# Cross attention with the maximum as ScalarE's bias and the row sum as its accumulated output

## The chip, the cores and the metric

The kernel runs on all eight cores of one Trainium2 chip. Each core takes four of the 32 sequences and has a copy of every weight; the cores exchange nothing. The metric is device time in microseconds (us) of the slowest core. A core has five engines with a queue of their own: TensorE (PE in the rows; PEld is its weight load), VectorE (DVE), ScalarE (ACT), GpSimd (POOL) and SyncE (SP), whose queue here issues all transfers.

## The reference, cut to what matters

The program is two blocks on x of shape (32, 256, 256): a cross attention and a local-attention network of two layers, then an attention with a convolution over its scores and a last gated network. The change concerns the first part alone:

```python
q = split_heads(layernorm(x) @ Wq.T + bq)        # 16 heads of 16
k = split_heads(ctx @ Wk.T + bk)                 # ctx: 77 rows for each sequence
v = split_heads(ctx @ Wv.T + bv)
scores = einsum('bhqd,bhkd->bhqk', q, k) / sqrt(16)
scores = where(mask == 0, -1e9, scores)
probs = softmax(scores, axis=-1)                 # over the 77 keys
x = x + merge_heads(einsum('bhqk,bhkd->bhqd', probs, v)) @ Wo.T + bo
```

## The kernel before

A core works through its four sequences in two steps (`UNROLL = 2`) of two sequences each, that is four tiles of 128 rows a step. Each step runs the cross attention, the two local layers, the convolved attention and the last network, one after the other; a few beginnings of the next step are interleaved with the end of the one before. The program writes out every engine's queue in order by hand; engines meet only at semaphores, whose names end in `_ready`.

The cross attention goes through `CROSS`, 16 units a step: each is one tile of 128 queries and four heads, so its scores are 128 rows of 4 x 77 = 308 columns. A unit passes these stations. TensorE makes the scores (`cross_scores`, L646). DVE adds the mask out of the bank into `E1` (L1810) and takes each row's negated maximum per head into `mx1` (L1812), which gives `e1_ready`. POOL adds the negated maximum to the 308 columns (`less_maximum`, L2243; `less1_ready`). ACT takes the exponential of all 308 columns in one instruction (L1305; `p1_ready`). DVE sums each head's 77 columns (L1889; `sum1_ready`), waits for that, and takes the reciprocals (L1891; `rs1_ready`). POOL multiplies by them (L2280; `pn1_ready`). TensorE transposes the four heads (L694), ACT copies the result out of the bank (`turned`, L1276), and TensorE multiplies with the values, for two units together (L709).

`E1`, `mx1`, `sums` and `rsums` have `E1R` = 6 places. The loops are skewed. At index u DVE handles the mask and maximum of unit u and the sum of unit u − 2; POOL the maximum of unit u and the multiplication of u − 2; ACT the exponential of u and the copy of u − 3; TensorE the scores of u + 5 and the transposes of u. Between them lie, in the first step only, four casts of the local layer's weights on ACT (L1245, at u = 7 to 10) and four subtractions for their low parts on DVE (L1906). For both steps, behind unit 13's reciprocal, DVE adds the first sequence's result to x and takes its moments (L1878, L1738), and POOL raises the variance to its power (L2237).

For the second step, the scores, mask and maximum of the first four units (`EARLY` = 4) are issued at the end of the first step; POOL subtracts their maximum there too. Their exponentials are the first that ACT does in the second step.

The local attention and the convolved attention use another form of softmax: `exponentials` (L1270) issues one exponential per head with `mx` as a bias of one value a row. Their maxima come from a DVE instruction with an accumulated output (L1924).

Of the kernel before, what the change touches and what calls it, by code (L numbers as in the profile page):

```python
# [16 lines left out]
P = 128  # L17
# [4 lines left out]
C = 77  # L22
# [70 lines left out]
def bass_cross_local_conv_mix_kernel(nc, a, out):  # L93

    with ExitStack() as ctx:
# [236 lines left out]
        def signal(name, count=1, by=1):  # L332
            s = sem(name)
            per_step[s], given[s] = (count, by), 0
            return s

        def due(s, it, n):

            count, by = per_step[s]
            return it * (count * by) + (n + 1) * by  # L340
# [74 lines left out]
        sm_masked = signal("sm_masked", NSM)  # L415
        rz_ready = signal("rz_ready", DEPTH * NT * 2 + NT)
        e1_ready, p1_ready, pt1_ready = signal("e1_ready", len(CROSS)), signal("p1_ready", len(CROSS)), signal("pt1_ready", len(CROSS))
        less1_ready, sum1_ready = signal("less1_ready", len(CROSS)), signal("sum1_ready", len(CROSS))
        e2_ready, p2_ready, pt2_ready = signal("e2_ready", DEPTH * len(LOCAL)), signal("p2_ready", DEPTH * len(LOCAL)), signal("pt2_ready", DEPTH * len(LOCAL))
        e3_ready, p3_ready, pt3_ready = signal("e3_ready", len(CONV)), signal("p3_ready", len(CONV)), signal("pt3_ready", len(CONV))  # L420

# [57 lines left out]
        def wide(ap, shape, axis):  # L479
            return ap.unsqueeze(axis).broadcast_to(shape)  # L480
# [736 lines left out]
        def _(act):  # L1217
# [5 lines left out]
            for s in range(UNROLL):  # L1223
# [77 lines left out]
                    ahead(ACT.Exp)  # L1301
                for u in range(len(CROSS) + 3):
                    if u < len(CROSS):
                        act.wait_ge(less1_ready, due(less1_ready, it, u))
                        f(E1[:, u % E1R, :], E1[:, u % E1R, :], ACT.Exp).then_inc(p1_ready, 1)  # L1305
                    if u >= 3:
                        turned(u - 3, ("t1", u - 3), C, pt1_ready)
                    if u == MID1 + 4:
                        if s == 0:
                            act.wait_ge(rows_zero, 16)  # L1310
                        features(1, 0)
                    if s == 0 and MID1 - 1 <= u < MID1 - 1 + len(QKV_PIECES):
                        weight_high(QKV_PIECES[u - (MID1 - 1)], "qkv", 0, qkv_high)
# [257 lines left out]
        def _(dve):  # L1571
# [25 lines left out]
            for s in range(UNROLL):  # L1597
# [251 lines left out]
                def cross_rows(u):  # L1849
                    return E1[:, u % E1R, :].rearrange("p (g n) -> p g n", g=4)  # L1850
# [32 lines left out]
                for u in range(len(CROSS) + 2):  # L1883
                    if u < len(CROSS) and u >= (EARLY if s else 2):
                        cross_softmax(u)
                    if u >= 2:
                        w = u - 2
                        dve.wait_ge(p1_ready, due(p1_ready, it, w))
                        v.tensor_reduce(sums[:, w % E1R, :], cross_rows(w), AX_X, ALU.add).then_inc(sum1_ready, 1)  # L1889
                        dve.wait_ge(sum1_ready, due(sum1_ready, it, w))  # L1890
                        v.reciprocal(rsums[:, w % E1R, :], sums[:, w % E1R, :]).then_inc(rs1_ready, 1)  # L1891
                    if u == MID1 + 4:
                        if s == 0:
                            dve.wait_ge(rows_zero, 16)
                        features(1, 0)
                    if u == MID1 + 7:
                        add_cross(0)
                        moments(1, 0, halves_of(x))
                    if u == MID1 + 9:
                        normalised(1, 0, whole_of(x), y)  # L1900
                    if s == 0 and MID1 + 1 <= u < MID1 + 1 + len(QKV_PIECES):

                        n = u - (MID1 + 1)
                        name, rows, cols = QKV_PIECES[n]
                        dve.wait_ge(qkv_high, n + 1)
                        tt(LOW[name][:, rows, cols], RAW[name][:, rows, cols], HIGH[name][:, rows, cols].bitcast(F32), ALU.subtract).then_inc(qkv_low0, 1)  # L1906
# [312 lines left out]
        def _(pool):  # L2219
# [11 lines left out]
            for s in range(UNROLL):  # L2231
# [4 lines left out]
                    r = rstd[:, 2 * bb:2 * bb + 2]  # L2236
                    g.tensor_tensor(r, r, half[:, 0:2], ALU.pow).then_inc(rstd_ready, 1)  # L2237

                def less_maximum(it, u):

                    pool.wait_ge(e1_ready, due(e1_ready, it, u))
                    e = E1[:, u % E1R, :].rearrange("p (g n) -> p g n", g=4)
                    g.tensor_tensor(e, e, wide(mx1[:, u % E1R, :], [P, 4, C], 2), ALU.add).then_inc(less1_ready, 1)  # L2243

                def weight_low(piece, high, n, done):


# [23 lines left out]
                    last.then_inc(rot_set, 1)  # L2271

                for u in range(len(CROSS) + 2):
                    if u < len(CROSS) and (s == 0 or u >= EARLY):
                        less_maximum(it, u)
                    if u >= 2:
                        w = u - 2
                        pool.wait_ge(rs1_ready, due(rs1_ready, it, w))
                        e = E1[:, w % E1R, :].rearrange("p (g n) -> p g n", g=4)
                        g.tensor_tensor(e, e, wide(rsums[:, w % E1R, :], [P, 4, C], 2), ALU.mult).then_inc(pn1_ready, 1)  # L2280
                    if u == MID1 + 7:
                        scale(1, 0)
# [63 lines left out]
                scale(5, 0)  # L2346
                g.memset(V1[0:C], 0.0).then_inc(v1_zero, 1)
                scale(5, 1)
                if s < UNROLL - 1:
                    for n in range(EARLY):  # L2350
                        less_maximum(it + 1, n)


        @block.sync
# [196 lines left out]
```

## Time and profile before

| | us |
|---|---|
| median of 2 runs (782.85 to 783.34) | 783.09 |
| profiled execution, its own time | 782.42 |
| span of its slowest core, core 5 | 780.6 |
| span of its fastest core, core 3 | 769.9 |
| PE busy in the span | 709.0 (91%) |
| DVE busy | 542.1 (69%) |
| ACT busy | 441.5 (57%) |
| POOL busy | 418.0 (54%) |

The span goes from the first to the last instruction of the slowest core; the execution's own time is 1.8 us more. An engine is busy while one of its instructions runs, waits left out. Matmuls are pipelined and their ends are modelled, so a TensorE that is always busy is not at its peak; its granted clock (1.00 is 2.4 GHz, 0.50 is 1.2 GHz) stands beside it in the table by stretch. Instructions of one engine overlap a little, so what counts for an engine that is never idle is the time from one start to the next.

### The profile page before, as it was taken

How to read it: one execution, taken by the hardware profiler on the slowest of the kernel's cores; microseconds unless marked ns; L12 is line 12 of the kernel's file. 1: busy time of each engine (PE TensorE's matmuls, PEld its weight loads, DVE VectorE, ACT ScalarE, POOL GpSimd, SP SyncE). 2: the span in 40 equal slices, each digit the busy share in tenths (PEclk: the TensorE clock that was granted, in tenths of full speed). 3: DMA queues.
4: the chain of work that ended last, by engine and by line, in shares of the span. 5: the costliest groups of instructions: out<-in, count | busy, mean ns of one | idle time of the engine just before them, and what ended most of it. 6: DMA issues, size and time to landing. Idle time of an engine off the chain costs nothing.

```text
span 780.6 us, 14978 instructions; the slowest of 8 cores (769.9 to 780.6 us)
## 1 busy us (share of the span) xinstructions
PE 709.0 (91%) x5252; PEld 597.2 (77%) x5252; DVE 542.1 (69%) x1653; ACT 441.5 (57%) x993; POOL 418.0 (54%) x459
## 2 busy tenths in 40 slices
PE   8888898888989889999998988999899999999986
PEld 6566786766779878887876766989778988887855
DVE  3979765849656776876769887673875567676645
ACT  1644874434846544765655547855487445676662
POOL 4767652619524465766505756535853238776600
PEclk9999999979999999999999999999999999999979
DMA  6940204031202067995200002000400124875300
GB/s 144 274 98 0 82 1 82 1 99 44 81 2 77 1 148 155 234 213 121 51 0 28 2 0 82 2 1 2 141 2 17 40 81 102 205 142 126 70 1 27
DMA packets 72354, 58.16 MB, mean 75 GB/s; under 512 B 7368, under 2 KB 70232, under 8 KB 72280
## 3 DMA queue, kind: packets, MB, share of 16 engines
q1 hardware_dynamic: 72280, 57.21, 29.9%
q8 instruction: 42, 0.69, 0.4%
q14 instruction: 32, 0.26, 0.1%
HBM read 49.59 MB, written 7.61 MB: 73 GB/s over the span
## 4 chain that ended last, share of the span: by engine, by line
PE 30%; DVE 11%; issue 6%; ACT 5%; POOL 3%; POOLq 0%; DVEq 0%; ACTq 0%
PE bank L1127 10%; PE bank L1140 2%; ACT e_cols L1270 2%; PE bank L566 2%; PE bank L978 1%; PE bank L597 1%; PE bank L1103 1%; PE bank L1064 1%; PE bank L905 1%; DVE h_cols L1945 1%; PE bank L1131 1%; PE bank L881 1%; PE bank L727 1%; DVE xn L1753 1%; PE bank L962 1%
## 5 line engine op out<-in xcount | busy, mean ns | idle before, releaser
L1127 PE MATMUL bank<-qk_cols,o_cols 128*128 128x129 f32 x1024 | 130.1, 280 | 4.2 <-DVE mx L2146 3.6
L1127 PEld LDWEIGHTS bank<-qk_cols,o_cols 128*128 128x128 f32 x1024 | 121.1, 193 | 9.6 <-issue 4.6
L2337 POOL TENSOR_TENSOR o_cols<-h_cols 128x256 f32<-128x256 f32 x128 | 77.3, 625 | 77.4 <-PE bank L1131 54.7
L1270 ACT ACTIVATE e_cols<-e_cols,mx 128x256 f32<-128x256 f32 (+1 forms) x256 | 108.0, 481 | 11.2 <-DVE mx L1924 9.4
L1276 ACT COPY e_cols<-bank 128x512 f32<-128x512 f32 (+1 forms) x144 | 83.7, 582 | 50.3 <-PE bank L1140 17.7
L2317 POOL TENSOR_TENSOR h_parts<-h_cols,o_parts 128x256 fp32r<-128x256 f32 x48 | 36.3, 765 | 75.6 <-ACT o_parts L1422 75.4
L2138 DVE TENSOR_TENSOR e_cols<-bank,third 128x512 f32<-128x512 f32 x64 | 44.2, 690 | 41.9 <-ACT third L1508 41.9
L2299 POOL TENSOR_TENSOR h_cols<-h_cols,rotl 128x512 f32<-128x512 f32 x32 | 55.7, 1741 | 30.1 <-DVE h_cols L1945 30.1
L485 POOL TENSOR_TENSOR o_cols<-h_cols 128x512 f32<-128x512 f32 x62 | 71.2, 1148 | 0.0
L2250 POOL TENSOR_TENSOR low_w<-raw_w,high_w 128x1408 fp32r<-128x1408 f32 (+1 forms) x16 | 40.3, 2521 | 31.2 <-ACT high_w L1245 31.2
L2237 POOL TENSOR_TENSOR rstd<-rstd,half 128x2 f32<-128x2 f32 x20 | 14.0, 702 | 79.1 <-DVE rstd L1746 79.1
L1507 ACT COPY third<-bank 128x256 f32<-128x256 f32 x64 | 23.9, 373 | 52.4 <-PE bank L1127 51.8
L2099 DVE TENSOR_TENSOR h_cols<-bank,keepT 128x512 f32<-128x512 f32 x64 | 44.0, 689 | 12.6 <-PE bank L1064 8.8
L978 PEld LDWEIGHTS bank<-V,e_cols 128*128 128x128 f32 x384 | 46.4, 191 | 4.5 <-issue 2.6
L978 PE MATMUL bank<-V,e_cols 128*128 128x65 f32 x384 | 49.7, 274 | 0.0
L1416 ACT ACTIVATE h_cols<-bank,w_b 128x256 f32<-128x256 f32 (+1 forms) x48 | 22.8, 475 | 47.2 <-PE bank L600 46.9
L2146 DVE CUSTOM_DVE_ANT_0 e_cols<-e_cols,bank 128x256 f32<-128x256 f32 x128 | 48.5, 416 | 0.0
L597 PE MATMUL bank<-F_high,low_w 128*128 128x256 f32 x176 | 46.8, 288 | 0.0
L597 PE MATMUL bank<-F_high,high_w 128*128 128x256 f32 x176 | 45.7, 281 | 0.0
L2018 DVE SCALAR_TENSOR_TENSOR h_cols<-bank,w_b,h_cols 128x256 f32<-128x256 f32 (+1 forms) x48 | 22.7, 479 | 30.0 <-ACT h_cols L1416 29.8
L1140 PE MATMUL bank<-w_ident,e_cols 128*128 128x128 f32 x256 | 39.4, 277 | 1.3 <-ACT e_cols L1276 1.3
L581 PE MATMUL bank<-high_qkv,F_high 128*128 128x512 f32 x96 | 40.5, 422 | 0.0
(294 smaller groups left out, 1908.2 us busy)
## 6 DMA issues: line engine op xcount, KB each, us to landing
qk_cols<-tap_rows SPq DMA_DIRECT2D x64, 260.0 KB, 4.7
raw_qkv<-in_L_ffn_wqkv SPq DMA_DIRECT2D x8, 768.0 KB, 6.4
raw_w<-in_w1p SPq DMA_DIRECT2D x32, 176.0 KB, 5.0
key_parts<-qk_parts SPq DMA_DIRECT2D x16, 256.0 KB, 6.0
qk_parts<-query_parts SPq DMA_DIRECT2D x26, 128.0 KB, 3.6
qk_parts<-key_parts SPq DMA_DIRECT2D x26, 128.0 KB, 3.8
raw_w<-in_w2p SPq DMA_DIRECT2D x24, 128.0 KB, 4.3
raw_wo<-in_L_ffn_wo SPq DMA_DIRECT2D x16, 128.0 KB, 3.7
```

What stands on the lines that cost most here:

```text
L485: return op(S4[:, u % DR, 0:4:3].rearrange("p e j q -> p j q e"), kept[:, :, 0:T].rearrange("p j (q e) -> p j q e", e=2), kept[:, :, 2:T + ...
L597: mm(out, w["w1"][:, k, cols], F_high[:, k, bb, 1:T + 1], start=k == 0 and w is LOW, stop=False)
L978: last = mm(zs[h // 4][:, (h % 4) * (HD2 + 1):(h % 4 + 1) * (HD2 + 1)], PT[:, (u - 1) % PR, blk * P:(blk + 1) * P], V2[:, kt, h, :], start ...
L1127: last = mm(b[:, lo:lo + P + 1], S4[:, (u + 1) % DR, n, jt, :], band[:, (u + 1) % BR, n, jt:jt + P + 1][:, ::-1], start=j == 0 and jt == 0 ...
L1140: last = tp(b[:, (jt * 2 + i2) * P:(jt * 2 + i2 + 1) * P], E[:, (u - 1) % ER, i2 * T + jt * P:i2 * T + (jt + 1) * P], ident[:])
L1270: last = f(e, e, ACT.Exp, bias=mx[:, u % ER, g:g + 1], scale=sign)
L1276: copy(PT[0:rows, u % PR, :], bank_of(key)[0:rows, :]).then_inc(probs_turned, 1)
L2099: tt(S0[:, n % SR, :, 1:T + 1], b[:, :].rearrange("p (j i) -> p j i", j=2), keepT[:], ALU.mult).then_inc(s0_ready, 1)
L2138: tt(e, wide(bank_of(("c3m", n))[:, 0:T], [P, 2, T], 1), third[:], ALU.add).then_inc(pq_ready, 1)
L2146: last = v.tensor_tensor_reduce(e[:, i, :], e[:, i, :], bank_of(("c3o", n))[:, i * T:(i + 1) * T], 1.0, HUGE, ALU.add, ALU.min, mx[:, n % ...
L2299: g.tensor_tensor(b4, q4, wide(sines, [P, H2, 2, HD2 // 2], 1), ALU.mult).then_inc(qb_ready, 1)
L2337: last = g.tensor_tensor(S4[:, u % DR, n], after, middle, op)
```

## The change

ACT no longer takes one exponential of 308 columns, but four of 77, one for each head. Each has that head's negated maximum as bias, and writes the sum of its results into `sums` as an accumulated output. ACT waits for DVE's maximum itself, and from unit 6 on also for the reciprocal of the unit six before, whose place in `sums` it overwrites. DVE's sum and its wait, POOL's subtraction, the four early subtractions and the two semaphores between them are gone.

```diff
-        less1_ready, sum1_ready = signal("less1_ready", len(CROSS)), signal("sum1_ready", len(CROSS))
...
                     if u < len(CROSS):
-                        act.wait_ge(less1_ready, due(less1_ready, it, u))
-                        f(E1[:, u % E1R, :], E1[:, u % E1R, :], ACT.Exp).then_inc(p1_ready, 1)
+                        act.wait_ge(e1_ready, due(e1_ready, it, u))
+                        if u >= E1R:
+                            act.wait_ge(rs1_ready, due(rs1_ready, it, u - E1R))
+                        for i in range(4):
+                            e = E1[:, u % E1R, i * C:(i + 1) * C]
+                            last = f(e, e, ACT.Exp, bias=mx1[:, u % E1R, i:i + 1], accum_out=sums[:, u % E1R, i:i + 1])
+                        last.then_inc(p1_ready, 1)
...
                         dve.wait_ge(p1_ready, due(p1_ready, it, w))
-                        v.tensor_reduce(sums[:, w % E1R, :], cross_rows(w), AX_X, ALU.add).then_inc(sum1_ready, 1)
-                        dve.wait_ge(sum1_ready, due(sum1_ready, it, w))
                         v.reciprocal(rsums[:, w % E1R, :], sums[:, w % E1R, :]).then_inc(rs1_ready, 1)
...
-                def less_maximum(it, u):
-
-                    pool.wait_ge(e1_ready, due(e1_ready, it, u))
-                    e = E1[:, u % E1R, :].rearrange("p (g n) -> p g n", g=4)
-                    g.tensor_tensor(e, e, wide(mx1[:, u % E1R, :], [P, 4, C], 2), ALU.add).then_inc(less1_ready, 1)
...
-                    if u < len(CROSS) and (s == 0 or u >= EARLY):
-                        less_maximum(it, u)
...
-                if s < UNROLL - 1:
-                    for n in range(EARLY):
-                        less_maximum(it + 1, n)
```

## Rows read from the trace of the kernel before

**Rows 1.** Stretches: from:to, length, busy PE PEld DVE ACT POOL, clock, DMA, GB/s.
```profile
20.00:25.00 5.00, 2.61 (x11) 1.32 (x9) 4.83 (x15) 1.38 (x3) 2.80 (x5) 0.99 1.00 329
25.00:30.00 5.00, 5.00 (x33) 3.88 (x34) 4.76 (x15) 3.12 (x6) 4.66 (x7) 0.67 0.92 237
35.00:40.00 5.00, 3.58 (x38) 2.11 (x30) 4.86 (x11) 3.74 (x8) 4.17 (x5) 1.00 0.91 233
...
430.00:435.00 5.00, 5.00 (x56) 3.63 (x55) 4.79 (x14) 3.71 (x8) 4.38 (x8) 1.00 0.01 3
```

**Rows 2.** Order of time: start, length, engine, line, operation; DVE in one unit.
```profile
431.38 0.47 DVE L1812 TENSOR_REDUCE mx<-e_cols 128x4 f32<-128x308 f32 x1
...
431.78 0.46 DVE L1889 TENSOR_REDUCE sums<-e_cols 128x4 f32<-128x308 f32 x1
...
432.27 0.18 DVE L1891 RECIPROCAL rsums<-sums 128x4 f32<-128x4 f32 x1
...
432.37 0.45 DVE L1810 TENSOR_TENSOR e_cols<-bank,negm 128x308 f32<-128x308 f32 x1
...
432.85 0.47 DVE L1812 TENSOR_REDUCE mx<-e_cols 128x4 f32<-128x308 f32 x1
```

**Rows 3.** Order of time: PE and ACT in the same stretch.
```profile
430.69 0.66 PE L709 MATMUL bank<-e_cols,qk_cols 77*32 77x128 f32 x16
...
430.80 0.58 ACT L1276 COPY e_cols<-bank 77x512 f32<-77x512 f32 x1
...
431.28 0.46 ACT L1305 ACTIVATE e_cols<-e_cols 128x308 f32<-128x308 f32 x1
...
433.39 0.66 PE L709 MATMUL bank<-e_cols,qk_cols 77*32 77x128 f32 x16
```

**Rows 4.** Groups by line, 405 to 456 us: busy and mean ns, idle before.
```profile
L2243 POOL TENSOR_TENSOR e_cols<-e_cols,mx 128x308 f32<-128x308 f32 x16 | 11.2, 698 | 8.9 <-DVE mx L1812 7.9
```

**Rows 5.** Order of time: ACT in the first local attention, exponentials with bias.
```profile
100.48 1.28 ACT L1270 ACTIVATE e_cols<-e_cols,mx 128x128 f32<-128x128 f32 x4
...
103.16 0.91 ACT L1270 ACTIVATE e_cols<-e_cols,mx 128x256 f32<-128x256 f32 x2 [0.19 <-DVE mx L1924]
```

**Rows 6.** Order of time: ACT behind the second cross attention, a small instruction.
```profile
449.55 0.37 ACT L1256 CAST F_high<-bank 128x256 fp32r<-128x256 f32 x1 [0.85 <-PE bank L549]
449.82 0.20 ACT L1254 CAST F_high<-F 128x1 fp32r<-128x1 f32 x1
449.91 0.38 ACT L1256 CAST F_high<-bank 128x256 fp32r<-128x256 f32 x1
```

**Rows 7.** Order of time: DVE instructions with accumulated output, first local attention.
```profile
102.35 0.42 DVE L1924 CUSTOM_DVE_ANT_0 e_cols<-bank,w_causal 128x256 f32<-128x256 f32 x1
...
102.69 0.08 DVE L1924 DVE_READ_ACCUMULATOR2_ANT mx<- 128x1 f32 x1
102.69 0.42 DVE L1924 CUSTOM_DVE_ANT_0 e_cols<-bank,w_causal 128x256 f32<-128x256 f32 x1
```

**Rows 8.** Order of time: markers of the two cross attentions, first and second step.
```profile
22.93 0.47 DVE L1812 TENSOR_REDUCE mx<-e_cols 128x4 f32<-128x308 f32 x1
...
32.39 0.83 ACT L1245 CAST high_qkv<-raw_qkv 128x768 fp32r<-128x768 f32 x1
...
47.62 0.18 DVE L1891 RECIPROCAL rsums<-sums 128x4 f32<-128x4 f32 x1
...
55.22 0.66 PE L549 MATMUL bank<-w_ident,y 128*128 128x128 f32 x4
...
421.75 1.49 ACT L1305 ACTIVATE e_cols<-e_cols 128x308 f32<-128x308 f32 x4
...
441.50 0.18 DVE L1891 RECIPROCAL rsums<-sums 128x4 f32<-128x4 f32 x1
...
449.08 0.65 PE L549 MATMUL bank<-w_ident,y 128*128 128x128 f32 x4
```

**Rows 9.** Waits: who waited for whom, total, times, longest; a transfer behind the stage.
```profile
PEld bank L744 <- DMA qk_cols<-in_L_xattn_ctx_W: 3.3, 1, 3.3
```

## The prediction

> **What bounds the kernel now.** I first read the page: TensorE is busy 91% of the span and no other engine above 69%, so a change on VectorE (DVE), ScalarE (ACT) and GpSimd (POOL) can only pay or cost where TensorE waits for one of them. The change touches the cross attention alone. It runs twice on a core, once in each step, so the second view is the busy time by stretch, for where it lies: about 21 to 55 us and 421 to 449 us. In a settled stretch of the second one DVE is busy 4.79 of 5 us, POOL 4.38 and ACT 3.71 [rows 1]. TensorE also counts 5.00 there, but a busy TensorE may be a stretched one, so the third view is the order of time, unit by unit (a unit is four heads of one tile of 128 queries; 16 units per step).
>
> DVE starts a unit's maximum, 0.40 us later the sum of an earlier unit, 0.49 us later a reciprocal, 0.10 us later the next mask addition, and the next maximum 0.48 us after that: 1.47 us per unit without a gap [rows 2]. TensorE's sixteen products with the values, which come once in two units, are 2.70 us apart, so 1.35 us a unit while it catches up [rows 3]. POOL makes two passes of the same shape over the unit's rows, the subtraction at 0.70 us [rows 4]; taken alike, that is 1.40. ACT needs 0.46 for the exponential and 0.48 from a copy's start to the next start [rows 3], under 1.0. **DVE bounds the stage at 1.47, with POOL and TensorE close behind and ACT a half unit free.** Sixteen units of 1.47 are 23.5 us, and the stages' other time is start and tail.
>
> **The change, part by part.** All edits together go through one question: who bounds a unit afterwards.
>
> DVE loses the sum (0.49 us per unit [rows 2]) and its own wait between sum and reciprocal: 1.47 becomes 0.98. POOL loses one of two passes: 1.40 becomes 0.70 [rows 4]. TensorE stays at 1.35. The four early units of the second step also lose their subtraction on POOL, at the end of the first step; I cost that at nothing, since those exponentials were not issued until the step began anyway (ACT's first four there are back to back from 421.75 [rows 8]).
>
> ACT loses one exponential of 308 columns and gains four of 77 with a bias operand and an accumulated output. Without the accumulator the price is in the rows of the other attentions: four exponentials with bias of 128 columns take 1.28 us together, two of 256 columns 0.91 [rows 5]. ACT's instructions overlap by 0.10 us: a copy lasts 0.58 and the next starts after 0.48, a cast 0.37 and 0.27 [rows 3, 6]. So the starts are (1.28 − 0.10) / 4 = 0.295 us apart at 128 columns and (0.91 − 0.10) / 2 = 0.405 at 256: 0.86 ns a column. At 77 columns that is 0.295 − 51 × 0.86 ns = 0.25 us, and one alone lasts 0.35.
>
> The accumulated output is an operation that ACT does nowhere in this trace, so it is bounded. From below: DVE has such outputs, and there a row of its own for reading the accumulator, 0.08 us, lies wholly beside the next instruction: that one starts at the same instant, 0.34 us after an instruction that itself lasts 0.42 [rows 7]. So 0 is possible: p, the start-to-start time of one accumulated exponential, is 0.25. From above: a second instruction on ACT that waits for the first to end, and that the next waits for in turn. ACT's smallest instruction, 128x1, takes 0.20 us [rows 6]: p = 0.35 + 0.20 = 0.55. Nearest is that same row seen another way: between neighbours that don't need it, the 128x1 instruction holds the next one back only 0.09 us (449.82 to 449.91). I take p = 0.25 + 0.09 = 0.34, because it is ACT's own row, and because DVE's pair shows no waiting for an end either. **ACT's unit is then 4 × 0.34 + 0.48 = 1.84 us, and ACT takes DVE's place as the bound**, 0.37 above the old unit.
>
> The new wait (for the reciprocal of six units before, as the sums' buffer has six places) stands in front of ACT's whole queue. It costs nothing: that reciprocal follows its exponentials by some 0.2 us, and six ACT units, 11 us, pass before it is asked for. The wait for DVE's maximum is no bound either: DVE may run two units ahead of the reciprocals, and its unit is 0.98.
>
> Now the sum, from markers in the trace. Both stages end at the transposes of the first normalised tile (55.22 and 449.08), 7.6 us after the reciprocal of unit 13 (47.62 and 441.50) [rows 8]. Behind that reciprocal on DVE lie the residual and moments of the first sequence, and units 14 and 15 wait behind them. I keep the 7.6 us, and where p is over 0.34 add 8 (p − 0.34) for the eight exponentials that still follow.
>
> *Second step.* ACT begins at 421.75. Up to unit 13's end it issues 56 exponentials, ten copies of 0.48 and one feature copy of 0.27 [rows 3, 6], with 0.13 for the last end and the signal: 421.75 + 56p + 5.2. With p = 0.34 that is 446.0, the end 453.6 against 449.1: +4.5. With 0.25 −0.5, with 0.44 +10.9, with 0.55 +18.0.
>
> *First step.* The first two units start as DVE delivers, earlier by POOL's 0.7; then the values' bias additions hold DVE, and unit 2's maximum is out at 22.93 + 0.47 = 23.40 [rows 8]. From 23.45 ACT issues 48 exponentials, ten copies, the feature copy and four casts of weights at 0.83 − 0.10 = 0.73: 23.45 + 48p + 8.1, and 7.6 behind. With 0.34 the end is 55.5 against 55.2: +0.3. It is less than in the second step because DVE lost time here to four passes over the same weights, which its freed time now covers. With 0.25 −4.1, with 0.44 +5.9, with 0.55 +12.0.
>
> Together +4.8 us. The profiled execution took 782.4 us, of which the span is 780.6; the median of the runs is 783.1, 0.7 above it. I add to the median: 787.9. No work that follows a stage waits for something outside it long enough to hide 5 us: the largest wait for a transfer behind the first stage is one of 3.3 us [rows 9], for weights whose loading is released by the work before it, so it moves along.
>
> **Rivals.**
>
> *The accumulator is free (p = 0.25).* ACT's unit is 1.48, as long as DVE's was; the start and the weight passes give 4.6 us back: 778.5. DVE's rows [rows 7] speak for it; against it, that ACT's smallest instruction is never seen to cost nothing.
>
> *The read-out waits for the exponential's end, but overlaps the next (p = 0.35 + 0.09 = 0.44).* Unit 2.24, +16.8: 799.9, just past 2%. For it: a sum is complete only with the last column. Against it: DVE's read begins before its instruction's end [rows 7]. The Trainium skill, page "ScalarE: Activation LUTs", section "Rules for kernel authors", budgets an ACTIVATE with a per-partition bias at about 0.3 us plus 0.83 ns per element; with 0.09 for the accumulator that is 0.454 each, and by the same sum 801.6. The trace does not bear the budget out for plain exponentials [rows 5]: four of 128 columns took 1.28 us, where it gives 1.63.
>
> *Slower: the accumulator makes ACT serial (p = 0.55).* The place is ACT's queue, eight instructions per unit of which none overlaps the next; the unit is 2.68 and the sum +30.0: 813.1. It decides from p = 0.43 on, where the loss passes 2%. For it: no row shows ACT with two accumulated outputs in flight. Against it: no instruction pair of ACT in these rows is without overlap.
>
> *TensorE's clock falls.* TensorE would be busy 1.35 of 1.84, 73%. In 25 to 30 us its granted clock was 0.67, a mix of 1.2 and 2.4 GHz, after 5 us with 2.61 busy; but with 3.58 of 5 busy at 35 to 40 it stayed at 1.00 [rows 1]. If it sat at 1.2 GHz, a unit would be 2 × 1.35 = 2.70 us on TensorE, and 28 units 0.86 longer each: +24 on the forecast, 812.
>
> **How the numbers follow.** Chances: forecast 0.47, free accumulator 0.13, overlapped wait 0.22, serial 0.12, clock 0.06. The likeliest case gives 787.9. Its own range, p from 0.31 to 0.38, is 785 to 793. The range of 777 to 803 takes in the free end and the overlapped wait with 3 us beyond it; serial and clock, 0.18, are left out. Some 2% (15.7 us) is what a measurement here can tell from no change. Faster by that has no case (the best is −5): 0.01. Slower: about half of the overlapped wait, serial, clock: 0.30. Within: 0.69.
>
> **What would show it.** In the changed profile: ACT's cross exponentials as groups of four with a short read row behind each, starts 0.34 us apart; ACT near full in 430 to 435, DVE near 0.98 of 1.84, POOL 0.70; the sum and subtraction rows gone; TensorE waiting for ACT and the clock at 1.00 in the settled stretch; second stage longer by about 5 us and the first hardly. It is wrong if the starts are under 0.28 or over 0.42 apart, if ACT has gaps for DVE's maximum, or if the difference lies outside the two stages.

## The result and the profile after

The changed kernel takes 788.64 us (median) against 781.65 us for the kernel before on the same chip. The ratio is 1.0091, with a 95% interval of 1.0071 to 1.0111: 7.1 us slower, inside 2%. In some executions of either kernel one die or both are granted a lower clock and take longer; the ratios leave these out. The profiled execution has a span of 786.4 us on its slowest core, core 4, where the one before had 780.6.

The busy table of the page shows the work move as the diff says: DVE from 542.1 to 530.8 us, POOL from 418.0 to 393.9, ACT from 441.5 up to 469.9. These are its rows after:

```profile
PE 706.7 (90%) x5252; PEld 594.4 (76%) x5252; DVE 530.8 (67%) x1621; ACT 469.9 (60%) x1217; POOL 393.9 (50%) x427
```

ACT in order of time, second cross attention, from the first copy among the exponentials to the next one (start, length, engine, line, operation):

```profile
430.38 0.56 ACT L1275 COPY e_cols<-bank 77x512 f32<-77x512 f32 x1
430.85 0.36 ACT L1308 ACTIVATE e_cols<-e_cols,mx 128x77 f32<-128x77 f32 x1
431.11 0.18 ACT L1308 ACTIVATION_READ_ACCUMULATOR e_cols<-e_cols,mx 128x1 f32 x1
431.20 0.34 ACT L1308 ACTIVATE e_cols<-e_cols,mx 128x77 f32<-128x77 f32 x1
...
432.23 0.56 ACT L1275 COPY e_cols<-bank 77x512 f32<-77x512 f32 x1
```

Each accumulated exponential is two rows: the exponential, and 0.26 us later a row that reads the accumulator, with the next exponential 0.09 behind it. Exponentials start 0.35 us apart here (0.343 over a run of sixteen), and from copy to copy a unit is 1.85 us. DVE's unit was 1.47 [rows 2].

Busy time by stretch (from:to, length, busy PE PEld DVE ACT POOL, clock, DMA share, GB/s), after, core 4; the first, second and fourth row stand beside [rows 1]:

```profile
25.00:30.00 5.00, 2.82 (x27) 2.10 (x31) 3.86 (x13) 5.00 (x27) 2.78 (x5) 1.00 1.01 270
35.00:40.00 5.00, 3.95 (x36) 2.90 (x35) 3.31 (x7) 5.00 (x21) 1.40 (x2) 1.00 1.01 303
45.00:50.00 5.00, 4.25 (x26) 2.86 (x26) 3.09 (x10) 5.00 (x25) 2.06 (x3) 0.50 0.67 125
430.00:435.00 5.00, 4.44 (x27) 2.99 (x26) 2.40 (x8) 5.00 (x26) 2.04 (x4) 0.50 0.00 0
```

ACT is the engine that is always busy; DVE has fallen from 4.79 to 2.40 of 5 us in the settled stretch and POOL from 4.38 to 2.04. The last column but two, TensorE's granted clock, is at 0.50 in two of these stretches.

**Where the time went.** I measure each stage from its first exponential to the first transposes of the normalised tile, on all eight cores. Before, the first stage is 33.6 us and the second 27.1 to 27.3. After, the second is 32.9 to 33.3 on seven cores and 33.9 on one, in the mean 5.9 longer. The first is 35.9 to 37.7, in the mean 3.4 longer, of which 0.8 is only that its first exponential starts earlier: 0.04 us behind DVE's maximum, no longer 0.82 with POOL between. So the two stages cost 5.9 and 2.6 us. The remainder of a core's span is 709 to 720 us before and 706 to 716 after, in the mean 5.0 shorter after, of which 0.5 lies ahead of the first stage. With one profiled execution of each kernel the cause of the rest stays open, so 8.5 and the timed 7.1 agree only to within a few us.

### The profile page after: what moved, and what is told of

Same layout as the page of the kernel before. It is cut to its first block, busy times and chain, and to the rows that moved or that the text cites. A ratio compares the mean times of both kernels' runs of the same rounds, so it can differ in the third digit from the quotient of the medians.

```text
span 786.4 us, 15158 instructions; the slowest of 8 cores (776.2 to 786.4 us)
## 1 busy us (share of the span) xinstructions
PE 706.7 (90%) x5252; PEld 594.4 (76%) x5252; DVE 530.8 (67%) x1621; ACT 469.9 (60%) x1217; POOL 393.9 (50%) x427
## 4 chain that ended last, share of the span: by engine, by line
PE 29%; DVE 10%; ACT 8%; issue 6%; POOL 2%; POOLq 0%; DVEq 0%; ACTq 0%
PE bank L1126 10%; ACT e_cols L1308 2%; PE bank L1139 2%; PE bank L565 2%; ACT e_cols L1269 2%; PE bank L977 1%; DVE h_cols L1947 1%; PE bank L596 1%; PE bank L1102 1%; PE bank L610 1%; DVE ss L1936 1%; PE bank L1063 1%; ACT e_cols L1275 1%; PE bank L1130 1%; PE bank L880 1%
## 5 line engine op out<-in xcount | busy, mean ns | idle before, releaser
L1126 PEld LDWEIGHTS bank<-qk_cols,o_cols 128*128 128x128 f32 x1024 | 121.2, 193 | 10.4 <-issue 4.8
L1269 ACT ACTIVATE e_cols<-e_cols,mx 128x256 f32<-128x256 f32 (+1 forms) x256 | 107.6, 479 | 10.6 <-DVE mx L1926 9.4
L2311 POOL TENSOR_TENSOR h_parts<-h_cols,o_parts 128x256 fp32r<-128x256 f32 x48 | 36.3, 767 | 75.5 <-ACT o_parts L1426 75.3
L1308 ACT ACTIVATE e_cols<-e_cols,mx 128x77 f32<-128x77 f32 x128 | 44.5, 358 | 3.8 <-DVE mx L1816 3.8
```

The lines of the kernel that those rows point to most:

```text
L1126: last = mm(b[:, lo:lo + P + 1], S4[:, (u + 1) % DR, n, jt, :], band[:, (u + 1) % BR, n, jt:jt + P + 1][:, ::-1], start=j == 0 and jt == 0 ...
L1269: last = f(e, e, ACT.Exp, bias=mx[:, u % ER, g:g + 1], scale=sign)
L1308: last = f(e, e, ACT.Exp, bias=mx1[:, u % E1R, i:i + 1], accum_out=sums[:, u % E1R, i:i + 1])
```

## The experiments

**What one exponential costs: bias and accumulator apart.** Three kernels issue four exponentials of 77 columns: with the bias alone (DVE sums again), with the accumulator alone (POOL subtracts again), and with neither (DVE sums and POOL subtracts).

```diff
# bias alone
-    last = f(e, e, ACT.Exp, bias=mx1[...], accum_out=sums[...])
+    last = f(e, e, ACT.Exp, bias=mx1[...])
# accumulator alone, POOL subtracts
+    last = f(e, e, ACT.Exp, accum_out=sums[...])
# neither
+    last = f(e, e, ACT.Exp)
```

> Four exponentials of 77 columns with the maximum as bias, no accumulated output; DVE sums as before; POOL's subtraction is gone. Theory (each accumulator read-out adds 0.09 us to ACT's queue, and that makes ACT the bound): starts 0.25 us apart, ACT unit 4 x 0.25 + 0.48 = 1.48 us, DVE 1.47, so both stages are about as long as before: -2 to +1 us against the kernel before, a ratio of 0.997 to 1.001. Rival (splitting the exponential in four and its bias operand are the cost, the read-out hides): the ratio stays near 1.009.

> Four exponentials with accumulated output but no bias; POOL subtracts the maximum as before; DVE's sum is gone. Theory: the read-out costs 0.09 us again, an exponential without a bias operand starts the next after about 0.16, so 0.25 us together and an ACT unit of 1.48; POOL 1.40, TensorE 1.35, DVE 0.98. Second stage as before, first stage up to 4 us shorter, since DVE's passes over the weights no longer lie in its bound: ratio 0.994 to 1.000. Rival (an accumulated output costs more without a bias, or ACT can't overlap it): starts 0.34 us apart and more, ratio 1.009.

> The kernel before, with the one exponential of 308 columns cut into four of 77, with neither bias nor accumulated output. It fills the fourth cell beside bias alone (starts 0.25 us apart), accumulator alone (0.25) and both (0.34). Theory (bias and accumulator each add about 0.09 us from start to start, and they add up): starts 0.16 us apart, one lasts 0.25, ACT's unit is 4 x 0.16 + 0.47 = 1.11, below DVE's 1.47, and the stages stay as before (33.6 and 27.1 to 27.3 us). Rival (0.25 us is a least time of any exponential on ACT, and only both operands together go above it): starts 0.25 us apart, unit 1.47, and the second stage longer by up to 1 us, as with bias alone.

ACT's rows in the second stage, a unit of each: bias alone, accumulator alone, neither.

```profile
432.69 1.10 ACT L1307 ACTIVATE e_cols<-e_cols,mx 128x77 f32<-128x77 f32 x4
433.70 0.56 ACT L1276 COPY e_cols<-bank 77x512 f32<-77x512 f32 x1
```

```profile
430.60 0.26 ACT L1309 ACTIVATE e_cols<-e_cols 128x77 f32<-128x77 f32 x1
430.76 0.19 ACT L1309 ACTIVATION_READ_ACCUMULATOR e_cols<-e_cols 128x1 f32 x1
430.86 0.25 ACT L1309 ACTIVATE e_cols<-e_cols 128x77 f32<-128x77 f32 x1
```

```profile
434.93 0.74 ACT L1307 ACTIVATE e_cols<-e_cols 128x77 f32<-128x77 f32 x4
435.57 0.56 ACT L1276 COPY e_cols<-bank 77x512 f32<-77x512 f32 x1
```

With the bias alone four last 1.10 us, so (1.10 − 0.10) / 4 = 0.25 from start to start. With the accumulator alone the starts are 0.25 apart too. With neither it is (0.74 − 0.10) / 4 = 0.16. With both it was 0.343. Each adds 0.09, and they add up. The Trainium skill, page "ScalarE: Activation LUTs", section "What ACT_TABLE_LOAD costs", states that a pointer operand such as this bias adds about 93 ns to an ACTIVATE and that neighbours overlap by about as much; these rows agree.

The ratios to before are 0.9989 (0.9923 to 1.0055) for the bias alone and 0.9996 (0.9947 to 1.0046) for the accumulator alone. Either form puts ACT at 4 × 0.25 + 0.47 = 1.47 us a unit, the time that DVE had. With the bias alone the first stage is 33.8 to 34.7 us and the second 28.1 to 29.6, in the mean 1.6 longer than before, where I expected it about as long; with the accumulator alone they are 32.0 on six cores (33.0 at most) and 28.1 on all eight. In the time of the kernel neither shows. Only both together put ACT's unit well past the old bound. With neither, the first stage is 33.6 us as before, the second 27.4 to 27.6 on seven cores and 28.8 on one.

**DVE's sum put back into a tile that nobody reads.**

```diff
+    v.tensor_reduce(idle_sums[:, w % E1R, :], cross_rows(w), AX_X, ALU.add).then_inc(sum1_ready, 1)
+    dve.wait_ge(sum1_ready, due(sum1_ready, it, w))
     v.reciprocal(rsums[:, w % E1R, :], sums[:, w % E1R, :]).then_inc(rs1_ready, 1)
```

> The changed kernel with DVE's sum put back into a tile that nobody reads. Theory (ACT alone bounds): DVE's unit is 0.98 + 0.49 = 1.47 us, under ACT's 1.84, so the settled stretch does not change; only the tail behind unit 13 and the four weight passes may show up to 1 us a stage: ratio 1.009 to 1.012. Rival (DVE and ACT share the bound through their mutual waits): 0.3 us or more a unit, 8 us or more together, ratio 1.018 or over.

Ratio 1.0127 (1.0031 to 1.0223), which holds the changed kernel's 1.0091. The second stage is 32.9 us on every core, as without the sum; the first is 37.2 to 38.7, against 35.9 to 37.7. Up to ACT's copy of the features it is 25.5 us with and without the sum; it is longer behind that copy, where the granted clock was 0.73 to 0.86, of which below. DVE does 0.49 us per unit more and ACT's pace does not move: DVE is no longer the bound.

**ACT's copy ahead of its exponentials.** My forecast for the second stage was 4.5 us, the trace says 5.9. First theory: the copies of the transposed units wait at the end behind exponentials of later units. So I put the copy of unit u − 3 ahead of the exponentials of unit u.

```diff
+    if u >= 3:
+        turned(u - 3, ("t1", u - 3), C, pt1_ready)
     if u < len(CROSS):
         ...                                  # the four exponentials
-    if u >= 3:
-        turned(u - 3, ("t1", u - 3), C, pt1_ready)
```

> The changed kernel with ACT's copy of unit u - 3 ahead of the exponentials of unit u. Theory: ACT's unit stays 1.84 us, but TensorE gets each copy 1.37 us earlier, which shortens the tail behind the last exponentials by about 1 us in each stage: 5 of the 7 us stay, ratio 1.005 to 1.008. Rival (the order does nothing): 1.009. Rival (TensorE's waits for the copies are the whole loss): 1.000.

It did not get shorter: the ratio of 1.014 (1.0052 to 1.0228) can't be told from the changed kernel's 1.0091, and the second stage is 33.6 to 36.2 us, longer than the changed kernel's on seven cores. On the three cores whose clock held at 1.00 behind the copy of the features, that part is 11.0 us against 10.3 to 10.4, so the order itself costs some 0.7 us. On the other five the clock was 0.75 to 0.87 and it is 12.2 to 13.7. The rows of ACT and TensorE at its end, core 6:

```profile
458.20 1.99 PE L565 MATMUL bank<-w_L_xattn_Wo,F 128*128 128x256 f32 x8
...
460.03 1.04 PE L693 MATMUL bank<-w_ident,e_cols 128*77 128x128 f32 x8
...
460.66 0.58 ACT L1275 COPY e_cols<-bank 77x512 f32<-77x512 f32 x1 [1.26 <-PE bank L693]
...
461.14 0.36 ACT L1310 ACTIVATE e_cols<-e_cols,mx 128x77 f32<-128x77 f32 x1
```

TensorE does the first sequence's output projection (1.99 us) before it transposes unit 11. The copy waits for that, and the exponentials of unit 14, which could have run, wait behind the copy. In the changed kernel this cover exists: unit 14's exponentials stand ahead of the copy. The order was right, and my theory fell.

**The right marker.** A marker on ACT is its copy of the first sequence's features (`features(1, 0)`, behind the exponentials of unit 12 and the copy of unit 9). It releases the products of units 8 and 9, the projection, and then TensorE's fixed order up to the end. Rows of the kernel before, beside [rows 8], and then of the changed kernel, both second stage:

```profile
438.42 0.37 ACT L1263 COPY F<-bank 128x256 f32<-128x256 f32 x1
...
438.84 0.66 PE L709 MATMUL bank<-e_cols,qk_cols 77*32 77x128 f32 x16
...
438.96 0.46 ACT L1305 ACTIVATE e_cols<-e_cols 128x308 f32<-128x308 f32 x1 [0.17 <-POOL e_cols L2243]
...
439.43 1.99 PE L566 MATMUL bank<-w_L_xattn_Wo,F 128*128 128x256 f32 x8
```

```profile
447.80 0.39 ACT L1262 COPY F<-bank 128x256 f32<-128x256 f32 x1
...
448.24 0.66 PE L708 MATMUL bank<-e_cols,qk_cols 77*32 77x128 f32 x16 [1.19 <-ACT F L1262]
...
449.10 0.37 ACT L1308 ACTIVATE e_cols<-e_cols,mx 128x77 f32<-128x77 f32 x1
...
449.44 0.59 ACT L1275 COPY e_cols<-bank 77x512 f32<-77x512 f32 x1
449.60 0.18 DVE L1893 RECIPROCAL rsums<-sums 128x4 f32<-128x4 f32 x1 [1.07 <-ACT e_cols L1308]
...
458.16 0.66 PE L548 MATMUL bank<-w_ident,y 128*128 128x128 f32 x4
```

From this copy to the end it is 449.08 − 438.42 = 10.66 us before and 458.16 − 447.80 = 10.36 after. On all eight cores of the changed kernel the second stage's value is 10.33 to 10.36. Before, it was no constant: 11.09 on two cores of the second stage, and 12.44 on all cores of the first. What held there was my own marker: from unit 13's reciprocal to the end it was 7.58 to 7.60 us in both stages on every core, so DVE's queue set the end. The first stage of the kernel before shows how: unit 14's sum comes behind the first sequence's moments on DVE, POOL multiplies after it, and TensorE waits for that.

```profile
49.79 0.47 DVE L1889 TENSOR_REDUCE sums<-e_cols 128x4 f32<-128x308 f32 x1
...
50.64 1.42 POOL L2280 TENSOR_TENSOR e_cols<-e_cols,rsums 128x308 f32<-128x308 f32 x2
...
51.40 0.66 PE L694 MATMUL bank<-w_ident,e_cols 128*77 128x128 f32 x4 [0.89 <-POOL e_cols L2280]
```

After the change the distance from that reciprocal to the end is 8.56 in the second stage on every core. To test the copy as the new marker, units 8 and 9 (ahead of the copy), and then units 14 and 15 (behind it), were done in the old way: POOL subtracts, one exponential of 308 columns, DVE sums.

```diff
-    act.wait_ge(e1_ready, due(e1_ready, it, u))
-    ...                                                      # four exponentials
+    if u in OLD:                                             # (8, 9), then (14, 15)
+        act.wait_ge(less1_ready, due(less1_ready, it, OLD.index(u)))
+        f(E1[:, u % E1R, :], E1[:, u % E1R, :], ACT.Exp).then_inc(p1_ready, 1)
+    else:
+        act.wait_ge(e1_ready, due(e1_ready, it, u))
+        ...
```

> The changed kernel with units 8 and 9 done in the old way (POOL subtracts, one exponential of 308 columns, DVE sums); their 2 x 1.02 us less on ACT lie ahead of ACT's copy of the first sequence's features, which stands behind unit 12's exponentials. In the changed kernel that copy starts 22.55 to 22.89 us after the second stage's first exponential, and the stage ends 10.33 to 10.36 us after it on every core; in the kernel before it was 10.66. Theory (ACT's queue up to this copy sets the stage, and from there on TensorE's own order of work does): the copy comes up to 2.0 us earlier, at 20.5 to 21.3 us, and the second stage is 30.9 to 31.7 us long instead of 32.9 to 33.3. Rival (the end hangs on ACT's whole queue up to its last copy): the same shortening of up to 2.0 us here; the next run tells the two apart. Rival (another engine is right behind ACT in the settled stretch): under 0.5 us shorter.

> The same edit for units 14 and 15, whose exponentials stand behind the copy of the first sequence's features in ACT's queue. Theory (from that copy on TensorE's own order of work sets the end, so that ACT's last exponentials don't count): the copy at 22.5 to 22.9 us, the second stage 32.6 to 33.3 us, not shorter by more than 0.3. Rival (the stage's end waits for ACT's last exponentials and the copies queued behind them, which is why the end came 8.7 us after unit 13's reciprocal instead of my 7.6): the second stage 1 to 2 us shorter, 31 to 32 us.

ACT's copy and the end, units 8 and 9 in the old way, core 5, whose first exponential of the stage starts at 417.46:

```profile
437.97 0.36 ACT L1264 COPY F<-bank 128x256 f32<-128x256 f32 x1
...
448.30 0.65 PE L550 MATMUL bank<-w_ident,y 128*128 128x128 f32 x4
```

The copy comes at 437.97 − 417.46 = 20.51 us, and 20.50 to 20.51 on five cores, where it was 22.54: 2.0 less. The end is 10.33 later, so the second stage is 30.8 us on five cores and 31.4 to 31.5 on three; the first lost 2.0 in the same way (33.8 to 33.9 on six cores; on the other two, 35.5, the clock fell behind the copy). With units 14 and 15 in the old way the copy is at 22.5 to 22.9 and the second stage at 32.9 to 33.3, unchanged. Each of the two kernels was timed once, so there is no ratio. **In the changed kernel the stage is ACT's queue up to this one copy, plus, where the clock holds, some 10.35 us of TensorE's own order with its waits for ACT's copies.** The exponentials of units 14 and 15, behind the copy, do not count.

**TensorE's clock and its filler.** On the path from the copy to the end stand matmuls of the identity by itself, which the kernel does in the last three units. In one kernel they were taken out, in another one more was done in every earlier unit.

```diff
# without
-    if u >= len(CROSS) - 3:
-        keep_clock(b, 3)
# with one in each earlier unit
+    keep_clock(b, 3 if u >= len(CROSS) - 3 else 1)
```

> The changed kernel without the filler matmuls (the ones that multiply the identity by itself) which TensorE does for the last three units of each cross attention. In the changed kernel's chain of waits these stand with 0.87, 0.67 and 0.86 us between the products of the last units. Theory (they lengthen the tail of the stage, which is what I put too short): each stage 1.5 to 2.4 us shorter than in the changed kernel (second stage 30.5 to 31.5 instead of 32.9 to 33.3), ratio to the kernel before 1.002 to 1.006. Rival (the tail waits for ACT's copies, and the filler only fills TensorE's wait): second stage within 0.4 us of the changed kernel, ratio 1.007 to 1.011. Rival (without them TensorE's clock falls to 0.50 in the tail and what follows): stage equal or longer, granted clock below 0.90 in the 5 us behind unit 13's reciprocal.

> The changed kernel with one filler matmul (identity by identity, 0.29 us of TensorE) for each unit ahead of its transposes, where only the last three units have them in the changed kernel. TensorE then has 1.64 us of work in a unit of 1.85. Theory (where the clock fell to 0.50 and 0.66 in the first stage, TensorE fell behind and ACT waited for it, 1.5 us at one place; that is part of what I put too low for the first stage): the first stage 0.5 to 1.5 us shorter than the changed kernel's 35.9 to 37.7, the granted clock in 45 to 50 us above 0.8, ratio to the kernel before 1.006 to 1.009. Rival (ACT is the bound throughout and the clock costs nothing): both stages as in the changed kernel within 0.3 us, ratio 1.008 to 1.011. Rival (the filler takes room that TensorE needs to catch up at the start): both stages longer by 0.5 us or more, ratio 1.010 to 1.014.

In the first stage of the changed kernel the copy comes 25.5 us after the first exponential on seven cores and 25.8 on one. From there to the end it is 10.4 us on two cores and 11.4 to 12.1 on the other six. Core 4 is one of the six, core 3 one of the two. Their stretches (same columns as above), first core 4, then core 3:

```profile
40.00:45.00 5.00, 2.61 (x28) 1.97 (x27) 3.58 (x8) 5.00 (x21) 1.40 (x2) 0.94 0.99 281
45.00:50.00 5.00, 4.25 (x26) 2.86 (x26) 3.09 (x10) 5.00 (x25) 2.06 (x3) 0.50 0.67 125
50.00:55.00 5.00, 4.76 (x42) 3.95 (x42) 2.67 (x13) 3.32 (x16) 1.04 (x3) 0.87 0.00 0
```

```profile
40.00:45.00 5.00, 3.19 (x24) 2.35 (x25) 4.18 (x10) 5.00 (x24) 0.80 (x3) 0.73 0.64 149
45.00:50.00 5.00, 4.67 (x38) 3.51 (x36) 3.10 (x10) 5.00 (x25) 2.07 (x3) 0.93 0.28 82
50.00:55.00 5.00, 4.79 (x62) 4.17 (x62) 2.72 (x11) 3.16 (x12) 3.87 (x11) 1.00 0.00 0
```

On core 3 the fall came earlier, ahead of the copy at 46.05 us, where ACT is the bound and TensorE has room; on core 4 it lies on the part behind the copy at 47.27. TensorE's projection on core 4 and on core 3, and ACT's wait that follows on core 4, in order of time:

```profile
48.75 3.22 PE L565 MATMUL bank<-w_L_xattn_Wo,F 128*128 128x256 f32 x8
```

```profile
47.10 2.00 PE L565 MATMUL bank<-w_L_xattn_Wo,F 128*128 128x256 f32 x8
```

```profile
52.44 0.58 ACT L1275 COPY e_cols<-bank 77x512 f32<-77x512 f32 x1 [1.54 <-PE bank L693]
```

With the clock at 0.50 (1.2 GHz) for most of it, the same eight matmuls take 3.22 us, not 2.00. With one filler per unit the part behind the copy is 10.6 to 10.7 us on all eight cores, and the clock from 45 to 55 us is at 1.00 on five of them and at 0.83 or above on the others: the spread is gone, at a price of 0.2 us for the filler. Core 4 there:

```profile
45.00:50.00 5.00, 3.80 (x36) 3.27 (x36) 3.13 (x11) 4.89 (x24) 1.76 (x3) 1.00 0.02 5
```

The first stage is 36.1 to 36.3 us on seven cores and 36.8 on one, in the mean 0.8 shorter, as the theory had it. So the clock cost 1.0 to 1.7 us on six of eight cores, in the mean 1.1. That the filler is what kept it up isn't shown: this is one execution, and without it the clock fell behind the first stage's copy on two of eight cores with units 8 and 9 in the old way, on four with 14 and 15, and on two in the kernel without any filler.

In the second stage of the changed kernel the clock counts too. The copy comes 22.5 us after the first exponential on the four cores whose mean clock up to it was 0.92, and 22.9 to 23.5 us on the four with 0.78 to 0.86; that is 0.3 us in the mean of eight.

The kernel with more filler has no ratio, and that of the kernel without filler (1.0153, 0.984 to 1.0466) is too wide to tell anything. The stages do: without filler the part behind the copy is 9.63 to 9.68 us on most cores, so the filler lengthens each tail by 0.7 us and not by the 1.5 to 2.4 that I expected; the remainder of it fills waits. In the first stage the part behind the copy is 10.6 and 10.9 on the two cores whose clock was 0.83 from 45 to 55 us, where the others had 0.96 or above. Neither the theory nor the first rival had the size right.

**One maximum for four heads.** If ACT pays per instruction and per operand, work should leave DVE and POOL without more instructions on ACT. In this version of the kernel before, one DVE instruction adds the mask and takes one negated maximum for the four heads of a row, and one exponential of 308 columns takes it as bias; POOL's subtraction is gone, DVE still sums. The scores are made with the opposite sign, so that a minimum is the negated maximum, and DVE writes one number more a unit. The probabilities are the same as long as no head's scores lie so far below another head's that their exponentials vanish; the kernel before has no such condition. A second run leaves out the filler as well.

```diff
-    softmax_input(cross_rows(n), mx1[:, n % E1R, :], bank_of(("s1", n)), 4, C, ...)
+    v.tensor_tensor_reduce(cross_rows(n), b, wide(negm[...], [P, 4, C], 1), 1.0, HUGE, ALU.add, ALU.min, mx1[:, n % E1R, 0:1])
...
-    f(E1[:, u % E1R, :], E1[:, u % E1R, :], ACT.Exp)
+    f(E1[:, u % E1R, :], E1[:, u % E1R, :], ACT.Exp, bias=mx1[:, u % E1R, 0:1], scale=-1.0)
```

> A version of the kernel before, to test the explanation that the changed kernel lost because it put work on ScalarE (ACT) that ACT does per instruction and not per column. Here one DVE instruction adds the mask and takes one negated maximum for all four heads of a unit, ACT takes one exponential of 308 columns with that one maximum as bias, DVE sums as before; POOL's subtraction and DVE's separate maximum are gone. Units by the rows so far: DVE 0.48 (mask and maximum together) + 0.49 + 0.10 = 1.07 us, ACT 0.45 + 0.47 = 0.92 (256 columns with bias take 0.405 us start to start, so 308 take 0.45), POOL 0.70, TensorE 1.35, which becomes the bound. Theory (the longest queue per unit sets the stage): 16 units from 1.47 to 1.35 us are 1.9 us a stage, plus up to 1 to 2 us of head start in the first step, so 4 to 7 us less than before: ratio to before 0.991 to 0.995. Rival (TensorE, which is then the bound, pays at a low clock what DVE gave): the second stage is as long as before, 27.1 to 27.3 us, and the ratio is 0.998 to 1.002. Rival (start and end of a stage decide, not the unit): also 0.998 to 1.002, with the settled units 1.35 us long and a longer wait at the end.

> The version with one maximum for four heads, without the filler matmuls of TensorE in the last three units. Its chain of waits has 0.86, 0.67 and 0.86 us of them between the last units' transposes and products, and TensorE bounds this version. Theory (they lie on the path where TensorE bounds): both stages 0.7 to 2.4 us shorter than with them (27.6 and 27.0 us), 1 to 4 us in the sum, ratio to the kernel before 0.983 to 0.988. Rival (they only fill waits for ACT's copies): stages within 0.3 us, ratio 0.987 to 0.991. Rival (without them the granted clock falls in the tail): the clock of the 5 us around the stage's end below 0.90, and the stage not shorter.

The first is faster than both kernels, though inside 2%: ratio to before 0.9888 (0.9841 to 0.9934), about 9 us, and more than I expected. TensorE and ACT in order of time, settled stretch of its second stage, core 1:

```profile
415.32 0.79 PE L647 MATMUL bank<-o_cols,h_cols 128*128 128x308 f32 x2
...
418.02 0.79 PE L647 MATMUL bank<-o_cols,h_cols 128*128 128x308 f32 x2
```

```profile
419.28 0.58 ACT L1277 COPY e_cols<-bank 77x512 f32<-77x512 f32 x1 [0.71 <-PE bank L695]
419.76 0.55 ACT L1306 ACTIVATE e_cols<-e_cols,mx 128x308 f32<-128x308 f32 x1
420.24 0.58 ACT L1277 COPY e_cols<-bank 77x512 f32<-77x512 f32 x1
```

Two units are 2.70 us apart, 1.35 each: TensorE bounds it and ACT waits for it. The second stage is 25.4 us on core 0, the 1.9 less that the theory gave, and 26.9 to 27.1 on the other seven, hardly less than before. The stretch from 2.5 to 7.5 us behind the stage's first exponentials, core 0 and then core 1:

```profile
417.00:422.00 5.00, 5.00 (x51) 3.76 (x52) 4.59 (x26) 4.03 (x9) 3.26 (x6) 1.00 0.04 13
```

```profile
411.00:416.00 5.00, 5.00 (x35) 3.73 (x34) 3.34 (x17) 3.10 (x6) 2.69 (x5) 0.71 0.05 15
```

So on core 1, at a clock of 0.71, TensorE pays back what DVE gave, as the first rival had it; on core 0 it does not. The other six cores have 0.66 to 0.73 in that stretch. The gain is in the first stage: 27.6 us on six cores against 33.6, 6.0 less, where I expected 3 to 4. There DVE carries the weight passes besides its units, and its unit is 1.00 us, 0.47 less, 7.5 us in 16; that this is the reason is argued and not tested. In the mean of eight cores the two stages are 5.7 and 0.4 us shorter, which leaves some 3 of the 9 us without an account.

Without the filler the ratio is 0.9943 (0.9914 to 0.9973), against an expected 0.983 to 0.988: no gain over the version that keeps it. There the clock rival came true: core 0, and then core 3 whose clock held, 45 to 50 us:

```profile
45.00:50.00 5.00, 4.33 (x42) 3.18 (x42) 0.42 (x1) 1.82 (x5) 2.47 (x11) 0.50 0.19 52
```

```profile
45.00:50.00 5.00, 3.06 (x44) 2.07 (x45) 2.33 (x7) 1.68 (x5) 4.67 (x15) 1.00 0.32 86
```

The first stage is 28.6 us on core 0 and 26.9 on core 3, where both have 27.6 with the filler: leaving it out costs 1.0 on the one and gives 0.7 on the other. In the mean of eight cores the first stage is 28.0 us without the filler and 27.9 with it, the second 26.3 and 26.8, so the stages show neither a gain nor a loss clear of the clock's spread.

## Why the prediction was right, and where it was not

**The bound, right.** ACT takes DVE's place. Forecast: 1.84 us a unit; measured 1.85. DVE can take its sum back without moving ACT's pace.

**The price of one accumulated exponential, right, and for the reason given.** p = 0.34 was 0.25 from other exponentials with bias plus the 0.09 by which ACT's smallest instruction delays its neighbour [rows 6]. The trace shows 0.343, and the experiments split it into 0.16 + 0.09 + 0.09. The free accumulator, the overlapped wait and the serial case are thereby out. By the budget of the Trainium skill, page "ScalarE: Activation LUTs", section "Rules for kernel authors", my estimate with 0.09 for the accumulator was 0.454, with no overlap between neighbours; the trace has 0.343.

**The start, right.** I had unit 13's exponentials end 446.0 − 421.75 = 24.25 us after the second stage's first; on core 4 of the changed kernel its last exponential starts at 449.10, and the next copy at 449.44, 24.5 us after 424.91. Its reciprocal comes 24.3 us after the first exponential on four cores, and 24.7 to 25.3 on the four with the lower clock.

**"I keep the 7.6 us", wrong: this is the step that failed.** The reciprocal of unit 13 was the marker from which I carried the end over. Before, that reciprocal came 2.1 us behind its exponential (439.4 to 441.5), since DVE was late, and DVE's queue set the end 7.6 us later in both stages. After, it comes 0.1 us behind, and the end does not follow it as closely: 458.16 − 449.60 = 8.6 us, on all eight cores. The marker sat on the engine that the change relieves, and TensorE's order behind the copy of the features took its place.

The copy of the features, on the engine that the change loads, gives nearly the right sum from the trace before: 52 exponentials × 0.34 + 10 copies × 0.48 = 22.5 us, plus 10.66, is 33.1 against 27.3, so +5.8; measured +5.9. In the first stage it is 23.45 + 44 × 0.34 + 10 × 0.48 + 4 × 0.73 = 46.1, plus 10.66, 56.8 against 55.2: +1.6, and measured +1.5 on the two cores without a fall of the clock. But this is worked out after the fact, and that 10.66 lies so near the later 10.36 is partly luck: with the first stage's own 12.44 its sum would have been +3.4.

**TensorE's clock, half right.** I gave it a chance only as a lasting fall for 24 us, and expected 1.00 in the settled stretch; in the rows of core 4 above it is 0.50 at 430 to 435 and in the first stage at 45 to 50. It rose again each time, and cost some 1.1 us in the mean of the first stages and 0.3 in the second. Before, it stood at 1.00 on all cores from 45 to 55 us. On core 4 TensorE was busy 2.61 of the 5 us from 40 to 45, at whose end the clock fell, waiting for ACT. What sets it off isn't settled by these runs.

**The sum.** Forecast 0.3 + 4.5 = 4.8; in the stages 2.6 + 5.9 = 8.5. Of the 3.7 between, the tail is 1.0 in each stage (8.6 for 7.6), the clock 1.1 and 0.3, and the remaining 0.3 to 0.4 lies in ACT's queue ahead of unit 13's reciprocal. Timed, the loss is 7.1 (5.5 to 8.7), so my 4.8 lies outside what was measured. That 787.9 came within 1 us of 788.64 is luck: I added to the 783.1 of two runs, and the kernel before, timed beside the changed one, took 781.65.

**The step with no cost, right.** On core 4 ACT's wait for the reciprocal six units back shows in no row: it waited for DVE once, 3.8 us at the start of the first stage, and otherwise only for TensorE.

## What to carry to other kernels

In these runs an exponential of ACT had a price of its own, one more for a bias operand and one more for an accumulated output; a pass that is cut into four pays them four times: 4 × 0.343 = 1.37 us, where one of 308 columns took 0.35 [rows 8]. Before work goes to an idle engine, work out that engine's new unit from start to start. Don't carry the end of the stage from a marker on the engine that is relieved: ask which queue sets the end afterwards, and add that one up. Where TensorE has to wait more, look at its granted clock in every stretch.

## What the runs showed of the hardware that I had not expected

A bias and an accumulated output each cost ACT 0.09 us from start to start, whichever is there alone, and 0.18 together (0.16, 0.25, 0.25, 0.343 at 77 columns). With 308 columns the bias shows as the same step in length: 0.55 us with it, 0.46 without [rows 3]. The accumulated output is a row of its own of 0.18 to 0.20 us, which begins before its exponential ends and holds the next one back by 0.09. And a clock at 0.50 behind the copy, on a path of 10.4 us, cost 1.0 to 1.7 us.
